# A graph network on one core: the joined stage's loop with four chunks in its body and three turns, in place of two and six

### What does this kernel compute?

```python
# graph attention over the edges
proj = (x @ gat_w.T).reshape(n, NH, FOUT)
s_src = jnp.sum(proj * gat_a_src, -1)
s_tgt = jnp.sum(proj * gat_a_tgt, -1)
e = jax.nn.leaky_relu(s_src[src] + s_tgt[tgt], 0.2)
exp_e = jnp.exp(e - jnp.max(e))
denom = jax.ops.segment_sum(exp_e, tgt, num_segments=n)
attn = exp_e / (denom[tgt] + 1e-16)
agg = jax.ops.segment_sum(proj[src] * attn[:, :, None], tgt, num_segments=n)
...
# state-space scan over the nodes in order of degree
xc, z = jnp.split(xs @ in_proj_w.T, 2, axis=-1)
xc = jax.nn.silu(sum((xp[k:k + n] * conv_w[:, k] for k in range(K))) + conv_b)
dbc = xc @ x_proj_w.T
dt = jax.nn.softplus(dbc[:, :DT_RANK] @ dt_proj_w.T + dt_proj_b)
dA = jnp.exp(dt[:, :, None] * A)
dBx = (dt * xc)[:, :, None] * Bm[:, None, :]
def step(h, t):
    dA_t, dBx_t, C_t = t
    h = dA_t * h + dBx_t
    return (h, h @ C_t)
_, y = lax.scan(step, zeros, (dA, dBx, Cm))
y = (y + xc * D_param) * jax.nn.silu(z)
return y @ out_proj_w.T
...
# then layer norms, a gate, a linear-attention mix, and 8 experts of which each node takes 2
```

### What was edited?

The loop's body holds four chunks instead of two, and the loop has three turns instead of six. The chunks, their order, their parity and all that a chunk does are as before; the first and the last chunk stay outside.

```diff
+        BODY = 4
+
         def chunks(eng, chunk):
             chunk(0, 0, True, False)
-            with eng.Fori(0, NCH // 2 - 1) as i:
-                for c in (1, 0):
-                    chunk(i * 2 + (1 if c else 2), c, False, False)
+            with eng.Fori(0, (NCH - 2) // BODY) as i:
+                for k in range(BODY):
+                    chunk(i * BODY + (k + 1), (k + 1) % 2, False, False)
             chunk(NCH - 1, 1, False, True)
```

### Where does the old version spend its time?

The page is one execution under the profiler, slowest core; times in us unless marked ns, Lnnn a source line. Parts: engine busy times, 40 slices in busy tenths (PEclk is TensorE's granted clock), DMA queues, the critical chain, the costliest instruction groups (busy, mean ns, idle before and its releaser), DMA issues. The chain is left out here.

```text
span 4164.7 us, 76617 instructions
## 1 busy us (share of the span) xinstructions
PE 3298.4 (79%) x17378; PEld 2203.3 (53%) x17379; DVE 2871.5 (69%) x5793; ACT 2095.9 (50%) x4438; POOL 1770.1 (43%) x1977
## 2 busy tenths in 40 slices
PE   7884247878878787788872788988886299999998
PEld 5663125555555554455551555555554166666666
DVE  5667749999999899999984667667674133333333
ACT  4555447887777787887761323323222133333333
POOL 0000647776777676666771133333333022222222
PEclk9996569999999999999996899999998699999999
DMA  2223234444445454445476121211211722222221
GB/s 82 72 88 117 65 91 120 122 124 118 123 120 125 120 124 113 121 122 116 120 119 167 27 61 47 71 52 55 67 40 36 240 33 33 33 33 33 33 33 28
DMA packets 383505, 358.70 MB, mean 86 GB/s; under 512 B 169267, under 2 KB 342965, under 8 KB 382948
## 3 DMA queue, kind: packets, MB, share of 16 engines
q1 hardware_dynamic: 297524, 178.07, 17.2%
q0 software_dynamic: 68944, 161.55, 16.3%
q10 hardware_dynamic: 16704, 15.45, 1.4%
HBM read 281.34 MB, written 73.61 MB: 85 GB/s over the span
## 5 line engine op out<-in xcount | busy, mean ns | idle before, releaser
L782 POOL DMA_INDIRECT g_got<-t_table,g_idx x896 | 1005.9, 1123 | 267.4 <-issue 248.4
L926 PE MATMUL g_acc_ps<-g_got,g_sel 128*128 128x260 f32 x1792 | 482.9, 417 | 183.0 <-DVE g_got L1371 139.8
L926 PEld LDWEIGHTS g_acc_ps<-g_got,g_sel 128*128 128x128 f32 x1792 | 361.4, 207 | 296.5 <-issue 230.2
L1314 DVE TENSOR_TENSOR_SCAN m_h<-m_decay,m_state,m_drive 128x448 f32<-128x448 f32 x448 | 504.2, 1167 | 10.5 <-issue 3.5
L2407 PE MATMUL e_h_ps<-e_w,e_xT 128*128 x848 | 400.7, 595 | 31.1 <-SPq L2357 30.7
L2430 PE MATMUL e_y_ps<-e_w,e_hT 128*128 x1696 | 383.8, 379 | 0.8 <-DVE e_y L2548 0.8
L865 PE MATMUL m_y_ps<-m_hc,m_ident 128*128 128x448 f32 x896 | 379.3, 545 | 1.0 <-DVE m_hc L1322 1.0
L2430 PEld LDWEIGHTS e_y_ps<-e_w,e_hT 128*128 128x128 f32 x1696 | 314.1, 190 | 39.6 <-issue 1.4
L2377 POOL COPY e_at<-e_who 128x1 int32 (+1 forms) x106 | 19.2, 181 | 666.4 <-ACT e_wy L2480 661.8
L1061 ACT ACTIVATE m_decay<-m_dt,m_a_neg 128x448 f32<-128x448 f32 x448 | 273.3, 659 | 48.6 <-issue 18.7
L2548 DVE TENSOR_TENSOR e_y<-e_y_ps,e_b 128x256 f32<-128x256 f32 x106 | 45.0, 425 | 324.5 <-PE e_y_ps L2430 324.5
(11 more groups left out here) (447 smaller groups left out, 7086.9 us busy)
## 6 DMA issues: line engine op xcount, KB each, us to landing
g_target<-in_targets SPq DMA_DIRECT2D x448, 128.0 KB
e_w<-in_ffn_W SPq DMA_DIRECT2D x16, 1024.0 KB, 10.0
g_got<-t_table,g_idx POOLq DMA_INDIRECT x896
e_rows<-t_xd ACTq DMA_DIRECT2D x106, 130.0 KB, 2.1
g_idx<-in_edges SPq DMA_DIRECT2D x448, 2.0 KB
t_table<-p_tab SPq DMA_DIRECT2D x14, 462.0 KB, 4.5
p_x<-in_xT SPq DMA_DIRECT2D x14, 448.0 KB, 5.0
t_xnT<-p_xn SPq DMA_DIRECT2D x14, 448.0 KB, 2.6
```

Of the source, the lines that this page charges most:

```text
L782: nc.gpsimd.indirect_dma_start(out=got[:, q, m, :], out_offset=None, in_=t["table"], in_offset=bass.IndirectOffsetOnAxis(ap=idx[:, q, m, 0 ...
L926: last = nc.tensor.matmul(acc_ps[:, b, 0:D + HEADS], sel[:, s % 2, b * PAIR + m, :], got[:, q, b * PAIR + m, 0:D + HEADS], start=(m == 0), ...
L1314: nc.vector.tensor_tensor_scan(h_t[:, k, :], decay[s % 2][:, k, :], drive[:, k, :], state[:, k, s:s + 1], ALU.mult, ALU.add).then_inc(scan ...
```

### How long did it take before?

| | before |
|---|---|
| time, median of 3 runs | 4156.77 us (4153.17 to 4161.37) |
| time of the profiled execution | 4166.57 us |
| its span, first to last instruction | 4164.7 us |
| VectorE busy in the span | 2871.5 us (69%) |
| TensorE busy in the span | 3298.4 us (79%) |
| ScalarE busy in the span | 2095.9 us (50%) |
| GpSimd busy in the span | 1770.1 us (43%) |
| mean granted TensorE clock | 0.913 |
| gated product of the first and of the last chunk starts at | 720.96 us and 2215.78 us |

### What was expected?

VectorE was taken to bound the joined stage. Three fewer jumps back at 5.6 us each (3.6 + 2.0) made 16.8 us, a little of it returning as waits, so 16 us: 4141 us expected, range 4133 to 4152 us.

### Did it help?

Change in run time: -0.32%.

| | before | after |
|---|---|---|
| time, median of 20 runs each | 4159.73 us | 4144.24 us |
| ratio of the times | | 0.9968, 95% interval 0.9958 to 0.9979 |
| time of the profiled execution | 4166.57 us | 4138.95 us |
| span of the profiled execution | 4164.7 us | 4137.0 us |
| gated product of the first and of the last chunk starts at | 720.96 and 2215.78 us | 709.45 and 2186.98 us |

By the ratio the kernel became 13.3 us faster (0.0032 x 4159.73), with an interval from 8.7 to 17.5 us. Of the 27.7 us, 11.5 us lie ahead of the first gated product. What lies behind the last gated product took 1947 to 1952 us in all of them.

What follows compares the result with a forecast made beforehand.

Steps and rivals of the forecast that it cites:

- each jump costs the same 5.6 us: In the joined stage's loop: every jump back costs 3.6 + 2.0 = 5.6 us, so three fewer save 16.8 us.
- VectorE bounds the stage, so what is saved there reaches the end: Joined stage: VectorE computes nearly all of each 113 to 119 us chunk; savings reach the end nearly one for one.
- A jump costs VectorE 3.6 us at once and 2.0 us ahead of the gated product, 5.6 us in all: VectorE at each jump: 3.6 us stopped on issue ahead of the score sum, then 2.0 us waiting for TensorE.
- The first term: VectorE's stop on issue ahead of the score sum at each jump back, put at 3.6 us.
- TensorE pauses at its own jump some 9 us later, with issue as the reason: TensorE, some 9 us behind VectorE's stop: its own jump starts the next sum 2.17 us late, on issue.
- A little of the 16.8 us comes back, which leaves 16 us: Joined stage: of 16.8 us saved, a little may return as VectorE's waits for other engines, leaving 16 us.
- The rival: the pause grows with the code that a turn brings in: At the loop's jumps: a body twice as long costs over twice as much each, giving 4166 us; no separate chance given.

### Why was the prediction right, and where its steps were off?

The main cause is shown: at every jump back of the loop VectorE and ScalarE stand still, and the chunk that holds the jump is longer, before the change by 5.5 us (118.7 us on average against 113.2 us). Three turns in place of six jump back twice in place of five times. In the profiles the eleven intervals between the first and the twelfth gated product fell from 1276.9 to 1259.4 us, 17.5 us, 16.3 us of it in the intervals that hold a jump; the kernel became faster by 13.3 us (8.7 to 17.5). With no jump on any engine the eleven intervals took 1238.2 us and none was longer than 113.9 us. With jumps on VectorE alone, the five intervals that hold one still stood 5.7 us above the others (117.3 against 111.6 us); by the eleven intervals against the kernel with no jump VectorE's five cost 3.5 us each, so how the price divides between the engines is not settled.

That each jump costs the same 5.6 us, whatever the body, is not shown. The two that are left after the change cost 4.8 and 6.5 us, and with six chunks in the body the one jump cost 2.6 us (116.0 against 113.5 us).

**VectorE bounds the stage, so what is saved there reaches the end.** Right. What lies behind the joined stage took 1947 to 1952 us in all profiles, and the stage's 17.3 us agree with the measured 13.3 us within its interval.

**A jump costs VectorE 3.6 us at once and 2.0 us ahead of the gated product, 5.6 us in all.** The sum was right for these two kernels: 119.67 and 118.02 us are the two intervals with a jump after the change, 113.2 us on average those without, 5.6 us apart. That is partly luck: the two differ by 1.7 us, and other stops of VectorE, of 1.3 and 2.1 us, lie in them. The first term was read from a row whose longest stop, 3.9 us, is no jump; it stands in the same chunk after the change, at 3.87 us, far from any turn. At the jumps VectorE stood 3.5 to 3.8 us before, 3.6 us on average as predicted, and 2.7 and 2.5 us after.

**TensorE pauses at its own jump some 9 us later, with issue as the reason.** Wrong, although the price was right. The sum at 955.60 us with an idle time of 2.17 us "issue" started 0.1 us after VectorE had finished weighing its rows (954.54 + 0.95 = 955.49 us). It waited for VectorE, which had itself been held up. The wait ahead of the gated product was made one step earlier, as the timelines of VectorE, ScalarE and TensorE before show:

```profile
945.42 0.17 DVE L1342 TENSOR_TENSOR g_z<-g_got,g_st_ps 128x16 f32<-128x16 f32 x1 [3.54 <-issue]
945.51 0.95 DVE L1371 TENSOR_TENSOR g_got<-g_got 128x768 f32<-128x768 f32 x1
```

```profile
944.80 1.23 ACT L1061 ACTIVATE m_decay<-m_dt,m_a_neg 128x448 f32<-128x448 f32 x2 [3.68 <-issue]
```

```profile
942.58 0.35 PE L854 MATMUL m_c_ps<-m_parts,m_pick 96*128 96x448 bf16 x1
946.66 3.83 PE L926 MATMUL g_acc_ps<-g_got,g_sel 128*128 128x260 f32 x8 [3.72 <-DVE g_got L1371]
...
951.40 1.84 PE L865 MATMUL m_y_ps<-m_hc,m_ident 128*128 128x448 f32 x4
```

VectorE's stop starves TensorE for 3.72 us, and the sum after it takes 3.83 us where the next one takes 1.99 us. The granted clock of these stretches (us, busy time and count of PE, PEld, DVE, ACT and POOL, granted clock, DMA share, GB/s) is 1.00 up to the stop, 0.50 behind it and then 1.00 again, the 2.4, 1.2 and 2.4 GHz levels:

```profile
942.00:944.00 2.00, 0.94 (x3) 0.12 (x2) 0.00 (x0) 0.00 (x0) 1.61 (x2) 1.00 0.42 80
...
946.00:950.00 4.00, 3.34 (x8) 2.67 (x9) 3.81 (x7) 2.81 (x9) 1.28 (x1) 0.50 0.52 109
...
954.00:958.00 4.00, 2.40 (x16) 1.88 (x16) 3.96 (x8) 1.27 (x5) 2.20 (x3) 1.00 0.58 145
```

So `m_y`, the product that the gated product waits for, ends at 953.24 us, and the gated product starts at 953.46 us. TensorE's own jump lies in the same gap of 3.72 us and does not show there beside VectorE's stop. It shows by itself only where VectorE has no jump: with VectorE's loop as one turn and the others at six, TensorE took up the weighed rows 2.0 us late at full clock (a sum of 2.02 us), and the gated product still waited 1.83 us.

**A little of the 16.8 us comes back, which leaves 16 us.** Not resolved: 16 us lies inside the interval of 8.7 to 17.5 us. With the loop lengthened on VectorE alone the kernel gained 7.9 us, on the other engines alone nothing (ratio 1.0009, 0.9996 to 1.0022), so the whole gain needs both: with VectorE's loop as one turn, the jumps of the others still lengthened their intervals by 2.8 us, and with the others' loops as one turn VectorE's did by 5.7 us.

**The rival: the pause grows with the code that a turn brings in.** It fell. The interval with the jump took 116.0 us with six chunks in the body and 118.7 us with two, and VectorE's own stop was shorter with the longer bodies: 2.2 to 2.7 us in eight jumps, against 3.0 to 4.4 us in twenty where its body held two chunks. With twelve chunks and no jump no interval was longer than 113.9 us. The rival's time, 4166 us, did not follow from its condition, over twice the price: two jumps at twice the price are 22.4 us, less than five at 5.6 us, and 4166 us would have needed some 19 us for each (an estimate from the five). But six chunks in the body made the kernel 30 us slower, 4191 us against 4161, which would have looked like this rival in the time alone. The profile put the loss in the fourteenth chunk, behind the loop, at 145 us against 105. That chunk gathers only padding, and all of it is one row of the table. With the padding spread over 256 rows that chunk took 92 us with two, four and six chunks in the body, and the kernel 4145.9, 4133.4 and 4125.7 us: the change is worth 13.3 us there too.

### What carries over to other kernels?

Price a loop's turn by the period of a tile that is written once a round, the rounds with the jump against those without, and over several of them: two jumps of one kernel differed here by 1.7 us. The stops of VectorE and ScalarE at one jump lay at the same time, and TensorE was slow behind them, so neither one stop nor their sum is the price. Lengthen the loop on every engine: VectorE alone gave 7.9 us, the others alone nothing, all of them 13.3 us. When a change moves the time the wrong way, compare the parts of the profile outside the change as well: here padding that gathered one row cost 53 us with six chunks in the body (145.0 against 92.0 us), more than the 38.7 us that the loop's eleven intervals lost with no jump left.

### What did the runs show of the hardware?

- A jump back stops an engine for microseconds: ScalarE 3.7 us on average before (18.7 us in five times) and 3.2 us after, VectorE 3.5 to 3.8 us before and 2.5 and 2.7 us after. VectorE's stop was the shorter one wherever its body held four or six chunks (2.2 to 2.7 us against 3.0 to 4.4 us); why is open. The engines' instruction queues moved less with three turns less (queue: packets, MB, share of 16 engines), before and after:

```profile
q8 instruction: 111, 1.82, 0.2%
q14 instruction: 222, 1.82, 0.1%
```

```profile
q8 instruction: 103, 1.69, 0.2%
q14 instruction: 213, 1.74, 0.1%
```

The Trainium skill, "Runtime: NRT & Kernel Launch", section "Instruction fetch mechanics", says that a taken branch to code outside the small window of instructions at hand must fetch it by DMA before the engine goes on. The traces fit this: stops at the jumps, and 0.21 MB less on these queues for three jumps less on each engine; that a stop is the fetch itself no row shows. "Advanced Engine Details and Errata" of the Trainium skill, section "Control Flow Timing", gives about 51 ns for a branch that is always taken. A jump back of this loop stops ScalarE and VectorE far longer, 2.2 to 4.5 us in all of these kernels.

- Gathers of one single row are slow, and by how much varies from kernel to kernel: 103 to 110 us in six kernels, 137 and 145 us in two, for the same chunk of padding, with a DMA share of 0.80 at 73 GB/s in the slowest, against 92 us at a share of 0.50 once 256 rows were named.

- The kernel with one turn of each loop executed 3525 instructions less (76617 to 73092), and its eleven intervals took 1238.2 us, 10 us less than five jumps at 5.8 us account for (1276.9 - 5 x 5.8 = 1247.9 us). 4.4 us of it lie in the ninth interval, where a stop of VectorE of 3.9 us that is no jump is gone; it is gone, too, where only the four other engines have one turn, and why is open.
